# Copies of the next head's projections by DMA alone, and an older output stage, in a fused attention and graph-convolution kernel

## The chip, the cores and the metric

The kernel runs on one core of one Trainium2 chip. The metric is device time in microseconds (us), the median of several runs. Before the change it is 823.62 us, the median of three (823.29 to 823.69).

## The reference

A graph of 2048 nodes with 256 features passes an attention block with 8 heads of width 64 and then a graph convolution, each behind a layernorm with a ReLU, each added to its input. `adj` is a 2048 x 2048 matrix of zeros and ones.

```python
h = maximum(layernorm(x), 0)
mask = maximum(adj, eye)
q, k, v = h @ Wqs, h @ Wks, h @ Wvs                 # per head, 2048 x 64
s = q @ k.T * 64 ** -0.5 + 0.01 * eye - 1e16 * (1 - mask)
x = x + sum over heads of softmax(s) @ v @ Wo
h = maximum(layernorm(x), 0)
dis = (adj.sum(axis=1) + 1e-8) ** -0.5
x = x + (dis[:, None] * adj * dis[None, :]) @ h @ W.T + b
```

## The kernel before

**Precision.** Matmuls take fp16 operands. A value that must keep more bits is split into a high fp16 part and a low one (the rest, a subtraction), and a product is summed from the parts. So many operations come in pairs, "high" and "low".

**Heads and steps.** The loop over heads is written out on each engine, and each head has 16 steps (`s` from 0 to 15 in the code). The last head goes on to step 32: from step 16 on its steps carry the output stage. Each engine works through its own list of instructions in that order and waits on semaphores. The order is that of the loops' bodies with a few tables, so where a call stands in the body settles what is queued behind what.

**Two ways through a head.** Half of the query rows (8 tiles of 128) go the "row" way, half the "column" way.
- A row tile, one every two steps: TensorE forms the scores of 128 queries by 2048 keys in two halves (line 1240), VectorE drains each half with mask and maximum (line 938), ScalarE takes the exponential (line 669) and then the high part, GpSimd subtracts for the low part in two halves of 128 x 1024 (`row_low`, line 598), SyncE issues DMA transposes, one for the high part (line 468) and two for the low (line 474), and TensorE weighs the values with what they bring (lines 1280 to 1282). A row passes from one of these stages to the next within seven steps; the table `LATER` puts the last row two steps later. VectorE then scales and keeps the result (line 961).
- The column way: TensorE forms scores turned over, two tiles of 128 keys by 512 queries, in every step (lines 1313 to 1315), ScalarE takes the exponential and the high part (lines 748 and 752), the low part is subtracted by GpSimd in even steps (line 627) and by VectorE in odd ones (line 1122), and TensorE weighs the values (line 1336 and its neighbours). It needs each query's maximum ahead of the head: the "max" tiles of the *next* head, two halves each, are formed from step 7 on (line 1226) and drained by VectorE (line 921).

**The packs.** A head's projections leave TensorE in two halves of 1024 columns, at steps 0 and 3 of the head before. VectorE splits each into `split_hi` and `split_lo` (128 x 1024, queries in partitions 0 to 63, keys in 64 to 127). Scores need them put together in other partitions, in the four tiles kA, kB, qA and qB of the buffer `packs`: six copies of 64 x 1024 fp16 (128 KB) per half. For head 0 VectorE makes four and GpSimd two. For heads 1 to 7 VectorE makes three (`pack`, lines 875 to 877, at steps 1 and 4), and SyncE issues DMAs for three (`pack_second`, lines 496 to 498, at steps 2 and 5). So the copies for heads 1 to 7 are made within heads 0 to 6. The "max" tile of step 7 is the first to read them: TensorE waits there for both kinds. GpSimd has a wait for VectorE's copies too, at step 5.

**SyncE's queue.** Nearly all DMAs are issued by SyncE from one list: the transposes above, the mask rows that stream from DRAM (line 461, 128 x 2048), the copies, the finished heads on their way to DRAM (line 484) and, in the last head, their way back.

**The output stage.** At steps 16 to 31 of the last head each of the 16 row tiles is split into high and low parts (`split_heads`: high part by VectorE, line 1024; low part of the first four by VectorE, line 1027, of the rest by GpSimd, line 630), turned by TensorE (line 1364), multiplied with Wo, and added to x by VectorE. Behind every four tiles stand the layernorm's scales, ScalarE's `normalise`, the high part (`high_g`, ScalarE, line 735) and the low part (`low_g`, VectorE, line 1059) of the normalised rows. The aggregation with `adj` (`group_into`, line 1385) takes groups of four row tiles for four blocks of columns of `adj`; four of these sixteen pieces lie inside the loop (`IN_LOOP`, steps 26, 27, 30 and 31), the rest behind it. Before it can read a block of `adj`, VectorE turns that block back from a mask to zeros and ones in four pieces (`restore`, table `RESTORE`, and `RESTORE_DIAG` for its diagonal).

Of the kernel before, what the change touches and what calls it, by code (L numbers as in the profile page):

```python
# [11 lines left out]
OUT_STEP = 16  # L12
# [40 lines left out]
def adj_preln_kernel(nc, x, adj, Wks, Wqs, Wvs, Wo, W1, b1, out):  # L53
# [56 lines left out]
    R_LAST = NR * (H - 1)  # L110

    LATER = {RT - 2: 0, RT - 1: 2}
# [50 lines left out]
    with ctx:  # L163
# [54 lines left out]
        def packs_moved(h, i): return 48 * (2 * (h - 1) + i)  # L218
# [174 lines left out]
        row_lo_dve = sem("row_lo_dve")  # L393
# [6 lines left out]
        o_lo_dve = sem("o_lo_dve")  # L400
# [17 lines left out]

        def wait_row_low(eng, r, half):

            if r < R_LAST:
                eng.wait_ge(row_lo, 2 * r + 1 + half)
            elif half == 0:
                eng.wait_ge(row_lo, R_LAST + r + 1)
            else:
                eng.wait_ge(row_lo_dve, r - R_LAST + 1)

        @block.sync
        def _(sp):
# [40 lines left out]
            def turn_low(r):  # L470

                for half in range(2):
                    wait_row_low(sp, r, half)
# [13 lines left out]
            def pack_second(h, i):  # L487
# [88 lines left out]
        def _(pool):  # L576
# [41 lines left out]
            for h in range(H):  # L618
                for s in range(ST if h < H - 1 else LAST_STEPS):
                    n = h * ST + s  # L620
                    if h < H - 1 and s == 5:
                        pool.wait_ge(packs_ready, 2 * h + 4)
# [5 lines left out]
                    for k in splits_at(s) if h == H - 1 and s >= OUT_STEP + OUT_BUFS - OUT_AHEAD else ():  # L628
# [5 lines left out]
            for n in range(NB):  # L634
                pool.wait_ge(g_norm, 2 * n + 2)
# [6 lines left out]
        def _(act):  # L642
# [29 lines left out]
            def row_high(r):  # L672

                act.wait_ge(row_exp, r + 1)
                if r >= 2:
                    for half in range(2):
                        wait_row_low(act, r - 2, half)
# [39 lines left out]
            def normalise(n, half):  # L717
# [4 lines left out]
                for u in range(half * TB // 2, (half + 1) * TB // 2):  # L722
# [4 lines left out]

            def high_g(n):

                act.wait_ge(g_norm, 2 * n + 2)  # L730
                if n < 2:
                    act.wait_ge(o_lo_dve, 2 * n + 2)
                else:
                    act.wait_ge(o_lo_pool, 2 * n + 2 - OUT_BUFS)
# [3 lines left out]
            for h in range(H):  # L738
                for s in range(ST if h < H - 1 else LAST_STEPS):
# [17 lines left out]
                    if s == 19:  # L757
# [9 lines left out]
                    if s in (22, 26, 30):  # L767
                        for half in range(2):
                            normalise((s - 22) // 4, half)
# [3 lines left out]
            for half in range(2):  # L773
                normalise(3, half)
            high_g(3)
# [5 lines left out]
        def _(dve):  # L781
# [82 lines left out]
            def pack(h, i, second):  # L864

                n, par = job("proj", h, i), h % 2
                cols = slice(i * HALF, (i + 1) * HALF)
                if not second:
                    dve.wait_ge(aux_done, n + 1)
                    if i == 0 and h == 1:  # L870
                        masks_stored(dve)
                        dve.wait_ge(maskT_filled, 2 * NCT)
                    if i == 0 and h > 1:
                        dve.wait_ge(scores_ready, (h - 1) * ST)
                    v.tensor_copy(kA(par)[0:64, cols], split_hi[64:128, :])
                    v.tensor_copy(kA(par)[64:128, cols], split_hi[64:128, :])
                    last = v.tensor_copy(qA(par)[0:64, cols], split_hi[0:64, :])
                    if h >= 1:
                        last.then_inc(packs_ready, 1)
                        dve.wait_ge(packs_ready, 2 * h + i + 1)  # L880
                else:
                    v.tensor_copy(qA(par)[64:128, cols], split_lo[0:64, :]).then_inc(packs_ready, 1)
                    dve.wait_ge(packs_ready, 2 * h + i + 1)

            PACK_AT = {1: (0, False), 4: (1, False)}

            def drain(kind, h, i):
# [3 lines left out]
                if kind == "proj":  # L891
                    if h >= 1 or i > 0:
                        dve.wait_ge(packs_ready, 2 * h + i)
                        if h == 0:
                            dve.wait_ge(packs_half, 2 * i)
                        elif h > 1 or i > 0:
                            dve.wait_ge(packs_dma, packs_moved(h, i))
                        else:
                            dve.wait_ge(packs_half, 4)
# [30 lines left out]
                elif kind == "row":  # L930
# [5 lines left out]
                    if r >= 2:  # L936
                        wait_row_low(dve, r - 2, half)
# [562 lines left out]
```

## Time and profile before

| | |
|---|---|
| median of 3 runs | 823.62 us (823.29 to 823.69) |
| the profiled execution | 823.99 us |
| its span on the core | 822.3 us |
| TensorE busy | 738.1 us, 90% of the span |
| VectorE busy | 648.7 us, 79% |
| ScalarE busy | 592.2 us, 72% |
| GpSimd busy | 440.4 us, 54% |
| DMA queue of SyncE (q1) | 335,456 packets, 161.65 MB, 91.1% of 16 engines' span |

The profile follows one execution. Its span runs from the first to the last instruction of the core; the execution's own time is 1.7 us longer. An engine's busy time leaves out waits. A row of a timeline gives start and duration in us, the engine, the line in the kernel's file, the operation, the tiles it writes and reads, and in brackets how long the engine had stood idle ahead of it and what ended that. PE is TensorE, DVE VectorE, ACT ScalarE, POOL GpSimd, SPq the queue of SyncE. A DMA share of 1 is 16 DMA engines busy all the time; the record also has shares a little above 1.

### The profile page before, as it was taken

The numbers are of one execution on the slowest core, as the hardware profiler recorded it, in microseconds if no ns is written. First come the engines' busy times: TensorE is split into PE (matmuls) and PEld (weight loads), VectorE is DVE, ScalarE is ACT, GpSimd is POOL, SyncE is SP. The second block draws the span as 40 slices with busy tenths as digits, with TensorE's granted clock in tenths as the row PEclk, the third lists the DMA queues.
The fourth block names the chain that finished last, engine by engine and source line by source line (L and its number), as shares of the span: only waits on it lengthen the run. The fifth ranks groups of instructions, "written<-read, shape, count | busy, mean of one in ns | idle before, by whom it ended". The sixth has DMA issues, their size and how long they took to land.

```text
span 822.3 us, 22737 instructions
## 1 busy us (share of the span) xinstructions
PE 738.1 (90%) x9572; PEld 471.9 (57%) x9572; DVE 648.7 (79%) x1224; ACT 592.2 (72%) x558; POOL 440.4 (54%) x221
## 2 busy tenths in 40 slices
PE   2558889999999999999999999999989878889898
PEld 2334456556655766565667565655656546765456
DVE  7897888898789888898887898889777888785502
ACT  5876688878877788778788788877877779454110
POOL 1100576767667776676676767766766446244100
PEclk9878999999999999999999999999999999799999
DMA  9998799999989999999999999999999998964002
GB/s 278 389 422 293 222 199 186 204 194 209 200 195 201 206 196 206 200 185 219 198 206 192 203 197 213 193 206 192 231 206 184 185 209 170 231 136 72 0 26 77
DMA packets 335558, 163.11 MB, mean 198 GB/s; under 512 B 308960, under 2 KB 318048, under 8 KB 333408
## 3 DMA queue, kind: packets, MB, share of 16 engines
q1 hardware_dynamic: 335456, 161.65, 91.1%
q8 instruction: 76, 1.25, 0.7%
q14 instruction: 26, 0.21, 0.1%
HBM read 70.65 MB, written 14.16 MB: 103 GB/s over the span
## 4 chain that ended last, share of the span: by engine, by line
PE 58%; DVE 21%; DMA 6%; SPq 5%; issue 5%; ACT 2%; POOL 2%; DVEq 0%; ACTq 0%; POOLq 0%
DVE work L938 6%; DMA work<-work 6%; PE aux_ps L1207 5%; PE aux_ps L1226 5%; PE scores_ps L1313 4%; PE scores_ps L1314 4%; PE scores_ps L1315 4%; PE aux_ps L1240 4%; PE aux_ps L1244 4%; DVE aux_ps L921 4%; PE aux_ps L1385 3%; PE acc_ps L1282 3%; SPq L468 3%; PE acc_ps L1280 3%; PE acc_ps L1281 3%
## 5 line engine op out<-in xcount | busy, mean ns | idle before, releaser
L598 POOL TENSOR_TENSOR work<-work 128x1024 f16<-128x1024 f32 x120 | 257.9, 2167 | 66.9 <-DMA work<-work 58.3
L627 POOL TENSOR_TENSOR work<-work 128x1024 f16<-128x1024 f32 x64 | 149.6, 2338 | 151.8 <-ACT work L752 144.1
L748 ACT ACTIVATE work<-scores_ps 128x1024 f32<-128x1024 f32 x128 | 130.3, 1018 | 109.4 <-PE scores_ps L1315 105.3
L921 DVE CUSTOM_DVE_ANT_0 aux_ps<-aux_ps,masks 128x1024 f32<-128x1024 f32 x120 | 146.5, 1232 | 42.9 <-PE aux_ps L1226 42.7
L938 DVE CUSTOM_DVE_ANT_0 work<-aux_ps,masks 128x1024 f32<-128x1024 f32 x128 | 155.8, 1217 | 14.5 <-POOL work L598 7.3
L752 ACT ACTIVATE work<-work 128x1024 f16<-128x1024 f32 x128 | 135.3, 1057 | 11.9 <-ACT work L748 0.4
L1336 PE MATMUL acc_ps<-values,work 128*128 128x65 f16 x1024 | 121.2, 194 | 7.5 <-DVE hT L961 3.3
L669 ACT ACTIVATE work<-work,row_shift 128x2048 f32<-128x2048 f32 x64 | 127.2, 1987 | 0.0
L1340 PE MATMUL acc_ps<-values,work 128*128 128x65 f16 x1024 | 121.7, 196 | 0.0
L679 ACT ACTIVATE work<-work 128x2048 f16<-128x2048 f32 x64 | 121.2, 1894 | 0.0
L1338 PE MATMUL acc_ps<-values,work 128*128 128x64 f16 x1024 | 121.0, 193 | 0.0
L1336 PEld LDWEIGHTS acc_ps<-values,work 128*128 128x128 f16 x1024 | 97.7, 99 | 33.2 <-issue 8.3
L1338 PEld LDWEIGHTS acc_ps<-values,work 128*128 128x128 f16 x1024 | 96.6, 97 | 21.0 <-issue 0.8
L1226 PE MATMUL aux_ps<-packs 128*128 128x512 f16 x256 | 79.7, 394 | 28.2 <-DVE row_max L938 14.2
L1280 PE MATMUL acc_ps<-values,work 128*128 128x64 f16 x1024 | 102.0, 193 | 3.1 <-DVE masks L961 2.7
L1240 PE MATMUL aux_ps<-packs 128*128 128x512 f16 x256 | 97.9, 382 | 6.2 <-DVE cmax L921 6.2
L1282 PE MATMUL acc_ps<-values,work 128*128 128x64 f16 x1024 | 102.2, 195 | 0.0
L1281 PE MATMUL acc_ps<-values,work 128*128 128x64 f16 x1024 | 102.1, 194 | 0.0
L1280 PEld LDWEIGHTS acc_ps<-values,work 128*128 128x128 f16 x1024 | 95.4, 99 | 11.2 <-issue 4.1
L1281 PEld LDWEIGHTS acc_ps<-values,work 128*128 128x128 f16 x1024 | 94.8, 97 | 7.4 <-issue 0.3
L1313 PE MATMUL scores_ps<-packs 128*128 128x512 f16 x256 | 97.8, 382 | 1.3 <-ACT mask_T L662 0.8
L1244 PE MATMUL aux_ps<-packs 65*128 65x512 f16 x256 | 98.2, 384 | 0.0
(169 smaller groups left out, 1421.8 us busy)
## 6 DMA issues: line engine op xcount, KB each, us to landing
masks<-mask_rows SPq DMA_DIRECT2D x83, 512.0 KB, 4.5
work<-in_adj_dram SPq DMA_DIRECT2D x16, 1024.0 KB, 9.2
mask_rows<-packs SPq DMA_DIRECT2D x8, 512.0 KB, 7.0
mask_rows<-masks SPq DMA_DIRECT2D x8, 512.0 KB, 6.6
packs<-split_lo SPq DMA_DIRECT2D x28, 128.0 KB, 2.7
heads_kept<-head_out SPq DMA_DIRECT2D x28, 128.0 KB, 4.3
work<-work SPq DMA_TRANSPOSE x192, 4.4
work<-in_x_dram SPq DMA_DIRECT2D x4, 512.0 KB, 5.4
```

The lines of the kernel that those rows point to most:

```text
L598: g_.tensor_tensor(row_lo_sb[:, cols], row_prob(r)[:, cols], row_hi_sb(r)[:, cols], ALU.subtract).then_inc(row_lo, 1)
L627: g_.tensor_tensor(prob_lo(n), prob(s), prob_hi(n), ALU.subtract).then_inc(lo_pool, 1)
L752: a.activation(prob_hi(n), prob(s), ACT.Copy).then_inc(hi_done, 1)
L921: v.tensor_tensor_reduce(out=aux_flat(n), in0=aux_flat(n), in1=rows[:, half * HALF:(half + 1) * HALF], scale=1.0, scalar=-3e38, op0=ALU.ad ...
L938: v.tensor_tensor_reduce(out=row_prob(r)[:, cols], in0=aux_flat(n), in1=mask_rows("row", h, t)[:, cols], scale=1.0, scalar=-3e38, op0=ALU. ...
L1240: m.matmul(ps[:, c, :], qA(par)[:, q:q + P], kA(par)[:, k0:k0 + QB], start=True, stop=False)
L1244: last = m.matmul(ps[:, c, :], qB(par)[0:65, q:q + P], kB(par)[0:65, k0:k0 + QB], start=False, stop=True)
L1280: m.matmul(dst, turned_hi(r)[:, t, :], values[:, par, t, KD:2 * KD], start=(t == 0), stop=False)
L1281: m.matmul(dst, turned_hi(r)[:, t, :], values[:, par, t, 0:KD], start=False, stop=False)
L1313: m.matmul(dst, kA(par)[:, k], qA(par)[:, q], start=True, stop=False)
L1336: m.matmul(acc(b)[:, u, 0:KD + 1], prob_hi(n)[:, cols], values[:, par, t, KD:VW], start=(t == 0 and u == 0), stop=False, skip_group_check= ...
L1338: m.matmul(acc(b)[:, u, 0:KD], prob_hi(n)[:, cols], values[:, par, t, 0:KD], start=False, stop=False, skip_group_check=True)
```

## The change

The copies: for heads 1 to 7 all six copies of a half are DMAs, issued by SyncE at steps 2 and 5. VectorE's `pack` is left for head 0 alone, where all is as before. GpSimd's wait at step 5 goes, and TensorE and VectorE wait for 96 per half on the DMAs' semaphore (six DMAs, 16 each) and no longer for VectorE's copies.

The output stage, on each engine:
- GpSimd makes both halves of a row's low part in the last head too (before, VectorE made the second half, line 1116), and the low parts of all 16 tiles of heads (before, of the last 12).
- VectorE splits the first three tiles at step 15 and the fourth at step 16 (before, the first at step 15 and the next three at step 16); `low_g` is one step earlier (23, 27, 31); the pieces of `adj` are restored by another table, and those of its block 0 behind the loop; the degree's root is refined at step 17 and not 20.
- ScalarE normalises four tiles and takes their high part in one step (22, 26, 30), where the high part had a step of its own (23, 27, 31).
- TensorE weighs the last row of the last head two steps earlier (`LATER` is empty), and the four pieces of aggregation in the loop stand two steps earlier (24, 25, 28, 29).

```diff
-    LATER = {RT - 2: 0, RT - 1: 2}
+    LATER = {}
...
     def splits_at(s):
-        return [k for k in range(NT) if max(OUT_STEP + k - OUT_AHEAD, OUT_STEP - (k == 0)) == s]
+        if s == OUT_STEP - 1:
+            return range(OUT_AHEAD)
+        return [k for k in range(OUT_AHEAD, NT) if OUT_STEP + k - OUT_AHEAD == s]
...
-    RESTORE = {7: [(2, 0)], 9: [(2, 1)], 11: [(2, 2)], 13: [(2, 3)], 19: [(3, 0)], 20: [(3, 1)], 21: [(3, 2)], 22: [(3, 3)],
-               27: [(0, 0)], 28: [(0, 1)], 29: [(0, 2)], 30: [(0, 3)]}
-    RESTORE_DIAG = {18: 2, 24: 3, 32: 0}
+    RESTORE = {9: [(2, 0)], 10: [(2, 1)], 11: [(2, 2)], 12: [(2, 3)], 19: [(3, 0), (3, 1)], 20: [(3, 2), (3, 3)]}
+    RESTORE_DIAG = {18: 2, 22: 3}
...
-        def packs_moved(h, i): return 48 * (2 * (h - 1) + i)
+        def packs_moved(h, i): return 96 * (2 * (h - 1) + i)
...
+                sp.dma_start(kA(par)[0:64, cols], split_hi[64:128, :]).then_inc(packs_dma, 16)
+                sp.dma_start(kA(par)[64:128, cols], split_hi[64:128, :]).then_inc(packs_dma, 16)
+                sp.dma_start(qA(par)[0:64, cols], split_hi[0:64, :]).then_inc(packs_dma, 16)
                 sp.dma_start(qB(par)[0:64, cols], split_hi[0:64, :]).then_inc(packs_dma, 16)
                 sp.dma_start(kB(par)[0:64, cols], split_lo[64:128, :]).then_inc(packs_dma, 16)
                 sp.dma_start(qA(par)[64:128, cols], split_lo[0:64, :]).then_inc(packs_dma, 16)
...
-                for half in range(2 if r < R_LAST else 1):
+                for half in range(2):
...
-                    if h < H - 1 and s == 5:
-                        pool.wait_ge(packs_ready, 2 * h + 4)
...
-                    if s in (23, 27, 31):
-                        high_g((s - 23) // 4)
+                        normalise((s - 22) // 4)
...
-                    if not last and s in PACK_AT:
-                        pack(h + 1, *PACK_AT[s])
...
+            for k in range(NT // TB):
+                restore(0, k)
+            restore_diag(0)
             scales(3)
...
                     if i == 0:
-                        pe.wait_ge(packs_ready, 2 * h + 2)
+                        pe.wait_ge(packs_ready, 2)
                         if h >= 1:
                             pe.wait_ge(packs_dma, packs_moved(h + 1, 0))
...
-            IN_LOOP = {26: (0, 0), 27: (1, 0), 30: (0, 1), 31: (1, 1)}
+            IN_LOOP = {24: (0, 0), 25: (1, 0), 28: (0, 1), 29: (1, 1)}
```

The diff says little of what stands ahead of what; two places in the instruction lists show it.

First SyncE's list around the second half of a head's copies (steps 4 to 7). Line 468 is the transpose of a row's high part, line 474 (twice) that of its low part, line 461 a mask row from DRAM. Before:

```order
L474 DMA_TRANSPOSE work<-work 128x8x128 [waits row_lo] x2
L461 DMA masks<-mask_rows 128x2048 [waits aux_done]
L468 DMA_TRANSPOSE work<-work 128x16x128 [waits row_weighed,row_hi]
L496 DMA packs<-split_hi 64x1024 [waits aux_done]
L497 DMA packs<-split_lo 64x1024
L498 DMA packs<-split_lo 64x1024
L461 DMA masks<-mask_rows 128x2048 [waits aux_done]
L474 DMA_TRANSPOSE work<-work 128x8x128 [waits row_lo] x2
```

After (the same lines are 462, 449 and 456 there):

```order
L462 DMA_TRANSPOSE work<-work 128x8x128 [waits row_lo] x2
L449 DMA masks<-mask_rows 128x2048 [waits aux_done]
L456 DMA_TRANSPOSE work<-work 128x16x128 [waits row_weighed,row_hi]
L484 DMA packs<-split_hi 64x1024 [waits aux_done]
L485 DMA packs<-split_hi 64x1024
L486 DMA packs<-split_hi 64x1024
L487 DMA packs<-split_hi 64x1024
L488 DMA packs<-split_lo 64x1024
L489 DMA packs<-split_lo 64x1024
L449 DMA masks<-mask_rows 128x2048 [waits aux_done]
L462 DMA_TRANSPOSE work<-work 128x8x128 [waits row_lo] x2
```

The copies stand at the same place, behind the same transpose of a high part and its two waits, but there are six; the mask row and the next row's low transposes stand behind all of them.

Then GpSimd's list at the end of the last head, where the column way's subtractions (line 627) end and the splitting of the output stage (line 630) begins. Before:

```order
L627 TENSOR_TENSOR work<-work 128x1024 [waits hi_done]
L598 TENSOR_TENSOR work<-work 128x1024 [waits lo_turned0_1,row_hi]
L598 TENSOR_TENSOR work<-work 128x1024 [waits lo_turned0_0,row_hi]
L630 TENSOR_TENSOR masks<-hT,masks 128x512 [waits o_hi_ready] x4
L630 TENSOR_TENSOR masks<-masks 128x512 [waits o_hi_ready] x8
```

After (the lines are 616, 589 and 619):

```order
L616 TENSOR_TENSOR work<-work 128x1024 [waits hi_done]
L589 TENSOR_TENSOR work<-work 128x1024 [waits lo_turned0_1,row_hi]
L589 TENSOR_TENSOR work<-work 128x1024 [waits lo_turned1_1]
L619 TENSOR_TENSOR masks<-hT,masks 128x512 [waits o_hi_ready] x4
L589 TENSOR_TENSOR work<-work 128x1024 [waits lo_turned0_0,row_hi]
L589 TENSOR_TENSOR work<-work 128x1024 [waits lo_turned1_0]
L619 TENSOR_TENSOR masks<-hT,masks 128x512 [waits o_hi_ready] x4
L619 TENSOR_TENSOR masks<-masks 128x512 [waits o_hi_ready] x8
```

Each row of the last head now takes two subtractions on GpSimd, and the low parts of the first four tiles, which VectorE made before, stand between the second-last row and the last.

## Rows read from the trace of the kernel before

**Rows 1.** The page: busy time, share, instructions; DMA share in 40 slices.

```profile
PE 738.1 (90%) x9572; PEld 471.9 (57%) x9572; DVE 648.7 (79%) x1224; ACT 592.2 (72%) x558; POOL 440.4 (54%) x221
...
DMA  9998799999989999999999999999999998964002
```

**Rows 2.** Busy time by stretch (us), a middle head; clock, DMA share, GB/s.

```profile
311.50:388.80 77.30, 75.39 (x1100) 48.01 (x1097) 67.00 (x117) 63.22 (x57) 52.74 (x24) 1.00 1.05 203
```

**Rows 3.** Waits of TensorE, 156 to 605 us: total us, times, longest.

```profile
PE aux_ps L1226 <- DVE row_max L938: 10.0, 11, 1.6
```

**Rows 4.** SyncE in order of time, two heads: start, us, line, what.

```profile
263.10 0.60 SPq L498 DMA_DIRECT2D packs<-split_lo  x1
...
336.78 3.07 SPq L468 DMA_TRANSPOSE work<-work  x1
339.90 0.59 SPq L496 DMA_DIRECT2D packs<-split_hi  x1
...
341.17 0.60 SPq L498 DMA_DIRECT2D packs<-split_lo  x1
```

**Rows 5.** TensorE's first tile for the next head; landing of line 498.

```profile
266.72 0.61 PE L1226 MATMUL aux_ps<-packs 128*128 128x512 f16 x2 [0.78 <-DVE row_max L938]
...
344.05 0.60 PE L1226 MATMUL aux_ps<-packs 128*128 128x512 f16 x2 [0.77 <-DVE row_max L938]
...
DMA to landing us min/median/max: 2.3/2.3/2.3
```

**Rows 6.** VectorE's copies of one half, in order of time.

```profile
335.68 0.92 DVE L875 COPY packs<-split_hi 64x1024 f16<-64x1024 f16 x1
336.61 0.42 DVE L876 COPY packs<-split_hi 64x1024 f16<-64x1024 f16 x1
```

**Rows 7.** GpSimd behind the copies, in order of time; its wait in brackets.

```profile
337.54 4.22 POOL L598 TENSOR_TENSOR work<-work 128x1024 f16<-128x1024 f32 x2 [1.23 <-DVE packs L877]
```

**Rows 8.** Waits of TensorE, head 0 (80 to 112 us).

```profile
PE acc_ps L1336 <- DVE work L1122: 1.8, 1, 1.8
PE aux_ps L1226 <- DVE row_max L938: 1.3, 2, 0.8
```

```profile
457.40:459.00 1.60, 0.04 (x1) 0.00 (x0) 1.59 (x3) 1.37 (x1) 1.60 (x1) 1.00 0.70 131
459.10:462.40 3.30, 3.30 (x68) 2.47 (x69) 1.98 (x4) 1.96 (x2) 3.30 (x3) 1.00 0.54 174
639.40:642.40 3.00, 0.03 (x1) 0.03 (x2) 3.00 (x4) 1.41 (x2) 0.63 (x1) 1.00 1.09 268
644.10:647.40 3.30, 3.30 (x31) 1.92 (x28) 2.94 (x4) 3.14 (x3) 0.98 (x1) 0.50 1.32 131
```

**Rows 10.** Waits of TensorE, last head and output stage (621 to 765 us).

```profile
PE aux_ps L1364 <- DVE masks L1027: 3.7, 1, 3.7
PE acc_ps L1336 <- DVE hT L961: 3.3, 1, 3.3
PE aux_ps L1240 <- DVE cmax L921: 3.0, 1, 3.0
PE acc_ps L1280 <- DVE masks L961: 2.7, 1, 2.7
PE scores_ps L1385 <- DVE hT L1059: 2.5, 1, 2.5
```

**Rows 11.** VectorE, GpSimd, ScalarE, last head and output stage, by time.

```profile
671.37 1.23 DVE L1116 TENSOR_TENSOR work<-work 128x1024 f16<-128x1024 f32 x1 [2.66 <-DMA work<-work]
...
710.82 1.15 POOL L630 TENSOR_TENSOR masks<-hT,masks 128x512 f16<-128x512 f32 x1 [2.42 <-DVE masks L1024]
...
729.04 1.04 ACT L735 ACTIVATE hT<-work 128x1024 f16<-128x1024 f32 x1
```

**Rows 12.** GpSimd and VectorE at one moment of head 0.

```profile
87.46 2.13 POOL L627 TENSOR_TENSOR work<-work 128x1024 f16<-128x1024 f32 x1 [2.28 <-ACT work L752]
...
87.52 3.15 DVE L1122 TENSOR_TENSOR work<-work 128x1024 f16<-128x1024 f32 x1
```

More of the change, by code:

```diff
@@ L417, in adj_preln_kernel @@
         NC = 7
[L419 to L426, printed above, removed]
         @block.sync
@@ L472, in turn_low @@
                 for half in range(2):
-                    wait_row_low(sp, r, half)
+                    sp.wait_ge(row_lo, 2 * r + 1 + half)
                     sp.dma_start_transpose(turned_lo(r)[:, half * MP:(half + 1) * MP, :],
@@ L627, in _ @@
                         g_.tensor_tensor(prob_lo(n), prob(s), prob_hi(n), ALU.subtract).then_inc(lo_pool, 1)
-                    for k in splits_at(s) if h == H - 1 and s >= OUT_STEP + OUT_BUFS - OUT_AHEAD else ():
+                    for k in splits_at(s) if h == H - 1 else ():
                         pool.wait_ge(o_hi_ready, k + 1)
@@ L675, in row_high @@
                 if r >= 2:
-                    for half in range(2):
-                        wait_row_low(act, r - 2, half)
+                    act.wait_ge(row_lo, 2 * (r - 1))
                     act.wait_ge(hi_turned[r % 2], 16 * (r // 2))
@@ L715, in block_roots, with normalise @@
                 a.activation(root[:, cols], ve[:, cols], ACT.Sqrt).then_inc(root_ready, 1)
-            def normalise(n, half):
+            def normalise(n):
                 act.wait_ge(rstd_ready, 3 + n)
@@ L721, in normalise @@
                     act.wait_ge(g_ready, n - 1)
-                for u in range(half * TB // 2, (half + 1) * TB // 2):
+                for u in range(TB):
                     k = GROUPS[n] * TB + u
@@ L726, in normalise @@
                 last.then_inc(g_norm, 1)
[L728 to L734, printed above, removed]
+                act.wait_ge(g_norm, n + 1)
+                act.wait_ge(o_lo_pool, 2 * n + 2)
                 a.activation(g_split[:, n * TB:(n + 1) * TB, 0, :],
@@ L756, in _ @@
                         row_high(r)
-                    if s == 19:
+                    if s == ST:
                         act.wait_ge(var_ready, 3)
@@ L767, in _ @@
                     if s in (22, 26, 30):
-                        for half in range(2):
-                            normalise((s - 22) // 4, half)
-                    if s in (23, 27, 31):
-                        high_g((s - 23) // 4)
+                        normalise((s - 22) // 4)
             block_roots(3)
-            for half in range(2):
-                normalise(3, half)
-            high_g(3)
+            normalise(3)
             for q in range(NB):
@@ L862, in mask_here, with pack @@
                     dve.wait_ge(mask_loaded[n % STREAMS], 16 * (n // STREAMS + 1))
-            def pack(h, i, second):
-                n, par = job("proj", h, i), h % 2
+            def pack(i):
                 cols = slice(i * HALF, (i + 1) * HALF)
[L868 to L885, printed above, removed]
+                dve.wait_ge(aux_done, job("proj", 0, i) + 1)
+                v.tensor_copy(kA(0)[0:64, cols], split_hi[64:128, :])
+                v.tensor_copy(kA(0)[64:128, cols], split_hi[64:128, :])
+                v.tensor_copy(qA(0)[0:64, cols], split_hi[0:64, :])
+                v.tensor_copy(qA(0)[64:128, cols], split_lo[0:64, :]).then_inc(packs_ready, 1)
+                dve.wait_ge(packs_ready, i + 1)
             def drain(kind, h, i):
@@ L891, in drain @@
                 if kind == "proj":
[L892 to L899, printed above, removed]
+                    if h == 0:
+                        dve.wait_ge(packs_ready, i)
+                        dve.wait_ge(packs_half, 2 * i)
+                    elif h > 1 or i > 0:
+                        dve.wait_ge(packs_dma, packs_moved(h, i))
+                    else:
+                        dve.wait_ge(packs_half, 4)
                     link(v.tensor_scalar(split_hi[:, :], aux_flat(n), 1.0 / WS, None, ALU.mult))
@@ L936, in drain @@
                     if r >= 2:
-                        wait_row_low(dve, r - 2, half)
+                        dve.wait_ge(row_lo, 2 * (r - 2) + 1 + half)
                     v.tensor_tensor_reduce(out=row_prob(r)[:, cols], in0=aux_flat(n), in1=mask_rows("row", h, t)[:, cols],
@@ L988, in _ @@
                 if first[0] == "proj":
-                    pack(0, first[2], False)
-                    pack(0, first[2], True)
+                    pack(first[2])
             BUILT = ((3, 4, 5), (6, 7), (8, 9, 10), (11,), (12,), (13,), (14,), (15,))
@@ L1062, in restore @@
             def restore(b, k):
-                if b >= CB0:
-                    dve.wait_ge(scores_ready, (H - 1) * ST + (b - CB0) * MP + 2 * k + 2)
-                elif k == 0:
-                    dve.wait_ge(adj_turned[b], 16 * TB)
+                if k == 0:
+                    if b < CB0:
+                        dve.wait_ge(adj_turned[b], 16 * TB)
+                    else:
+                        dve.wait_ge(scores_ready, (H - 1) * ST + (b - CB0 + 1) * MP)
                 part = (mask_T0 if b < CB0 else mask_T)[:, k * TB:(k + 1) * TB, b % 2 * QB:(b % 2 + 1) * QB]
@@ L1130, in _ @@
                         keep_row(r)
-                    for r in rows_at(n, TO_LOW):
-                        if r >= R_LAST:
-                            row_low(r)
                     for one in jobs[0:1]:
```

29 lines of the change are left out of this document (7 added, 22 removed).

## The prediction

> **What bounds the kernel now.** I read the page first. TensorE is busy for 90% of the span, and the 16 DMA engines for 9 tenths or more of nearly every slice up to the last quarter [rows 1]. So two resources are nearly full, and the question for every edit is which of them it loads. Next the busy times by head. A middle head takes 77.3 us, TensorE is busy for 75.39 of them, VectorE for 67.00, and the DMA share is 1.05 [rows 2]. TensorE's own waits then say who holds it up: over six heads (156 to 605 us) its longest entry is 11 waits, 10.0 us in all, at line 1226 for VectorE's drain of a row tile (line 938) [rows 3]. So in the heads TensorE is the bound, and VectorE costs it about 1.7 us a head. In the last head and the stage behind it the picture turns: single waits of 2.5 to 3.7 us, all for VectorE [rows 10].
>
> **The change, edit by edit.** The sum is made against the profiled execution, 823.99 us, which stands 0.37 above the median of the runs.
>
> *1. Copies, heads 1 to 6.* VectorE loses three copies per half, one of 0.92 us (it began while GpSimd was in an operation) and two of 0.42 [rows 6]: 1.8 us, twice a head. SyncE gains three DMAs per half at about 0.64 us of issue each, from start to start [rows 4]. Nobody waits long for the first half. The second half is different. SyncE can't start it earlier: its transpose at 336.78 waited for TensorE (the row sum of that step), and the copies stand behind that transpose. Today the copies are issued at 339.90, 340.53 and 341.17, and the last lands 2.3 us after its issue, at 343.5 [rows 4, 5]. TensorE's first tile for the next head reads what they bring, starts at 344.05, and had waited 0.77 us for VectorE [rows 5]. So the copies are early by 0.6 us. With six copies the last issue is 3 x 0.64 = 1.9 us later, at 343.1, and lands at 345.4. TensorE then stands still from about 343.0 (its 0.77 us wait, and another 0.3 us, are gone with the copies) to 345.4, and starts 1.3 us later than today. VectorE's 1.8 us are worth nothing there, since the wait for the landing ends last. In the head with more room, the copies' last issue is 3.62 us ahead of TensorE's tile and not 2.88 [rows 4, 5], so 0.6 us is lost. I take 1.3 for each of six heads: **+7.9 us**. Bounds: 0 (the landing never ends last) and 6 x 1.9 = 11.4 (no room at all).
>
> *2. The clock behind these stalls.* TensorE's stall in front of the tile grows from 0.77 us to some 2.4. Behind a stall of 1.6 us, just ahead of 459, the clock stayed at 2.4 GHz; behind one of 3.0 us, which ended at 642.4, the stretch from 644.1 to 647.4 ran at 1.2 GHz [rows 9, 10]. Half speed for 3.4 us costs a bound TensorE 1.7 us. The stalls I forecast lie between the two rows; I take four of the six as followed by half clock: **+6.8 us**, bounds 0 and 10.2.
>
> *3. Copies, head 0.* Here VectorE is on the path: TensorE waits 1.8 us for VectorE's subtraction of line 1122 and twice, 1.3 us in all, for row tiles [rows 8]. The copies go ahead of both. The copies' landing holds the gain down as above, though there is more room. I take **-2.5 us**, bounds -3.1 (both rows) and 0.
>
> *4. GpSimd's wait.* It costs GpSimd 1.23 us a head [rows 7]. Behind it GpSimd's next work needs the turned low parts, which arrive through the same SyncE queue that now carries 1.9 us more. I take 0: what the wait gave up, the later transposes take. If that cover is gone, 1.2 us of GpSimd, not of TensorE.
>
> *5. Last head.* GpSimd now makes both halves of a row's low part, 2.1 us each, and VectorE's eight subtractions of line 1116 go. These make VectorE stand in line for a DMA (2.66 us in one row [rows 11]) with the work that TensorE needs behind it, and three of TensorE's waits there, 3.3, 3.0 and 2.7 us, have this ahead of them [rows 10]. All returned would be -9.0; nothing if the loop of transpose, landing and subtraction sets the pace of the rows, which the DMA share of 1.05 speaks for. I take a third, **-3.0 us**. The second half on GpSimd ends about 0.9 us later than on VectorE (2.1 against 1.23); it is in the third.
>
> *6. Output stage.* The first transposes wait today 3.7 us for VectorE [rows 10]; then they wait for GpSimd, whose list has two row halves (4.2) and three parts of 1.15 us [rows 11] ahead: up to +1.2. The high part (1.04 us [rows 11]) moves in front of a head copy that TensorE needs, three times: up to +3.1. The group behind the loop no longer waits 2.5 us for VectorE [rows 10], and the aggregation starts two steps sooner. The restores of block 0, now behind the loop, I take as hidden, since TensorE needs that column block third. I take **-1.0 us**, bounds -2.5 and +4.3.
>
> Sum: 7.9 + 6.8 - 2.5 + 0 - 3.0 - 1.0 = +8.2 us. 823.99 + 8.2 = 832.2 for a profiled execution, 831.8 against the median of 823.62.
>
> **One rule weighed.** A subtraction of line 1122 took 3.15 us where a GpSimd subtraction had begun just ahead of it [rows 12]; the like of it on line 1116 takes 1.23 [rows 11]. So 1.92 us were lost. The Trainium skill (SBUF — State Buffer, Who interferes with whom) says that a VectorE instruction with two inputs in SBUF and a GpSimd one that reads SBUF exclude each other for a whole instruction, and the trace agrees. It speaks against edit 5, where GpSimd is busy for longer: by it the sum would rise by 1.92 us for each subtraction of the last head that falls behind a GpSimd half. I keep the sum as it is, because in the middle heads GpSimd makes both halves already and TensorE is still the bound [rows 2].
>
> **The rivals.**
> - *Faster (0.20).* The stalls of TensorE in the last head all go (-9.0 where I took -3.0), and no half clock follows in the heads (0 where I took 6.8): 831.8 - 6.0 - 6.8 = 819.0. It decides where the last head returns more than the copies cost, that is from about 7.9 - 2.5 - 1.0 = 4.4 us up. For it: VectorE is named in each of those waits. Against: the rows need their transposes whoever subtracts.
> - *No half clock (0.18).* The copies cost 7.9 but the clock stays: 831.8 - 6.8 = 825.0. For it: the 1.6 us stall cost no clock [rows 9].
> - *The DMA queue becomes the bound (0.12).* Three more copies of 128 KB per half lie ahead of every turned row, in engines that have no room (share 1.05 [rows 2]). If the 1.9 us of either half go through to the rows, a head costs 3.8 and not 1.3: 831.8 + 6 x 2.5 = 846.8. Against: SyncE stood waiting for TensorE ahead of 336.78, so the first half is caught up there.
> - *VectorE shut out (0.08).* GpSimd's second halves meet half of the eight subtractions of line 1122 in the last head: 4 x 1.92 = 7.7, so 831.8 + 7.7 = 839.5.
> That the change doesn't do what it says can be left out: the instruction lists show six copies on SyncE and none on VectorE.
>
> **How the numbers follow.** The forecast, 831.8, has 0.42; its own bounds run from 826 to 838. A measurement of this kernel can tell about 0.2%, 1.6 us, from no change. Faster by that: 0.20, the first rival. Within it: 0.09, the half of the second that ends below 825.2. Slower: the rest, 0.71. For 8 in 10 the range takes in the forecast, the second and the fourth rival and most of the first: 817 to 842; the DMA rival and the low end of the first are left out.
>
> **What would show it.** In the changed profile, TensorE's wait at the "max" tile of step 7 (two tiles, once a head) is 2 to 2.5 us, released by the DMA of the packs and not by VectorE's row drain; the step is wrong if that wait is 0.8 or less, or still VectorE's. Half clock shows behind that tile in about four heads of the six. A head takes about 79.5 us and not 77.3. VectorE's busy time per head falls by 3.6 us. In the last head TensorE's waits of 3.0 and 3.3 us are gone or smaller; if they are as long, now for GpSimd, edit 5 is wrong.

## The result and the profile after

The changed kernel takes **839.86 us** (median of four, 839.5 to 841.77); the kernel before took 823.45 in the runs beside it (821.79 to 823.69). The ratio is 1.0205 (95% interval 1.0173 to 1.0236): 16.4 us slower. The forecast was 8.2 us slower, and the range, 817 to 842, holds the time.

The page of the changed kernel, its engines and its DMA share [rows 1]:

```profile
PE 737.8 (88%) x9486; PEld 479.0 (57%) x9572; DVE 622.0 (74%) x1170; ACT 592.6 (71%) x558; POOL 455.7 (54%) x233
...
DMA  9997999999989999989999999999999999982002
```

VectorE lost 26.7 us of work, TensorE is busy for as long as before in sum (6.7 us longer in heads 1 to 6, 5.8 shorter behind them), and the span is 16 us longer (838.3). Where the time lies shows when heads are measured from VectorE's first row drain of a head to that of the next. Head 0 fell from 79.2 to 77.1 us, heads 1 to 6 together rose from 470.3 to 493.6 (**+23.3**), and from the last head's first drain to the end the kernel went from 198.3 to 193.2 (**-5.1**). The +23.3 are 16.6 us more of idle time and 6.7 more of busy time of TensorE.

The busy times by stretch, a middle head from its projection to the next [rows 2]:

```profile
316.50:398.10 81.60, 77.11 (x1094) 49.94 (x1100) 62.02 (x111) 63.32 (x57) 51.47 (x24) 0.96 1.01 199
```

VectorE has 4.98 us less to do, but the head takes 4.3 us more, and the mean clock is 0.96. The waits of TensorE over heads 1 to 6 [rows 3]:

```profile
PE aux_ps L1175 <- DMA packs<-split_lo: 23.3, 6, 5.4
PE aux_ps L1175 <- DVE row_max L901: 4.7, 6, 1.7
```

Once a head TensorE waits for the copies, 3.9 us in the mean. In one head, on SyncE and on TensorE [rows 4, 5]:

```profile
260.25 1.49 SPq L449 DMA_DIRECT2D masks<-mask_rows  x1
261.84 3.33 SPq L456 DMA_TRANSPOSE work<-work  x1
265.22 0.60 SPq L484 DMA_DIRECT2D packs<-split_hi  x1
...
268.42 0.60 SPq L489 DMA_DIRECT2D packs<-split_lo  x1
...
270.84 0.38 PE L1175 MATMUL aux_ps<-packs 128*128 128x512 f16 x1 [3.30 <-DMA packs<-split_lo]
```

The transpose ahead of the copies takes 3.33 us to issue, and SyncE comes to it from a mask row with a gap of 0.1 us. In the kernel before, the mask row ahead of the transpose at 336.78 [rows 4] leaves a gap of 2.7 us:

```profile
333.49 0.58 SPq L461 DMA_DIRECT2D masks<-mask_rows  x1
```

In the mean of heads 1 to 5 that gap was 2.7 us before and the transpose's issue 2.2; now they are 0.4 and 3.3. Seen from the head's first row drain, again in the mean of these five heads, the last copy is issued at 34.27 us and not 31.35, and TensorE's first tile starts at 36.95 and not 34.70.

Behind the stall, another head by stretches [rows 9]: the stall, then twice 3.4 us.

```profile
429.20:433.30 4.10, 0.01 (x1) 0.01 (x1) 1.06 (x4) 1.34 (x1) 1.74 (x1) 0.88 0.92 222
433.30:436.70 3.40, 3.38 (x29) 2.03 (x30) 1.31 (x2) 1.02 (x1) 0.54 (x1) 0.50 1.17 260
436.70:440.10 3.40, 3.40 (x56) 2.78 (x54) 0.60 (x1) 3.04 (x3) 3.40 (x2) 0.65 0.57 181
```

The granted clock is 0.50, that is 1.2 GHz, for 5.8 us behind the stall. All seven stalls (2.9 to 5.4 us, one in each of heads 0 to 6) are followed by such a stretch, of 3.4 to 5.9 us. In the last head and the output stage TensorE's waits are [rows 10]:

```profile
PE aux_ps L1323 <- ACT split_lo L697: 6.3, 3, 2.7
PE aux_ps L1310 <- POOL masks L619: 6.0, 1, 6.0
PE acc_ps L1229 <- DVE masks L924: 3.9, 2, 2.7
PE acc_ps L1285 <- DVE work L1073: 1.8, 2, 0.9
```

The wait of 3.0 us in the last head is gone and that of 3.3 is down to 1.0 us; that of 2.7 us (for `masks`) is still there. The first transposes of the output stage wait 6.0 us, now for GpSimd.

### The profile page after: what moved, and what is told of

It is laid out like the page before. It is cut to its first block, busy times and chain, and to the rows that moved or that the text cites. A ratio compares the mean times of both kernels' runs of the same rounds, so it can differ in the third digit from the quotient of the medians.

```text
span 838.3 us, 22569 instructions
## 1 busy us (share of the span) xinstructions
PE 737.8 (88%) x9486; PEld 479.0 (57%) x9572; DVE 622.0 (74%) x1170; ACT 592.6 (71%) x558; POOL 455.7 (54%) x233
## 4 chain that ended last, share of the span: by engine, by line
PE 58%; DVE 11%; DMA 8%; SPq 7%; issue 5%; POOL 5%; ACT 4%; another core or an unknown queue 0%; DVEq 0%; POOLq 0%; ACTq 0%
PE aux_ps L1175 6%; DMA work<-work 4%; PE aux_ps L1189 4%; PE scores_ps L1263 4%; POOL work L589 4%; PE scores_ps L1262 4%; PE aux_ps L1193 4%; PE aux_ps L1156 4%; PE acc_ps L1231 3%; DVE work L901 3%; PE aux_ps L1331 3%; PE acc_ps L1229 3%; PE acc_ps L1230 3%; PE scores_ps L1264 3%; DMA packs<-split_lo 3%
## 5 line engine op out<-in xcount | busy, mean ns | idle before, releaser
L589 POOL TENSOR_TENSOR work<-work 128x1024 f16<-128x1024 f32 x128 | 271.8, 2144 | 66.8 <-DMA work<-work 66.6
L616 POOL TENSOR_TENSOR work<-work 128x1024 f16<-128x1024 f32 x64 | 145.6, 2275 | 154.4 <-ACT work L734 154.2
L1175 PE MATMUL aux_ps<-packs 128*128 128x512 f16 x256 | 81.9, 404 | 46.5 <-DMA packs<-split_lo 26.3
L1287 PE MATMUL acc_ps<-values,work 128*128 128x64 f16 x1024 | 121.2, 194 | 0.0
L1285 PEld LDWEIGHTS acc_ps<-values,work 128*128 128x128 f16 x1024 | 98.1, 100 | 29.5 <-issue 5.4
L1229 PE MATMUL acc_ps<-values,work 128*128 128x64 f16 x1024 | 108.7, 198 | 5.2 <-DVE masks L924 3.9
L1231 PE MATMUL acc_ps<-values,work 128*128 128x64 f16 x1024 | 108.8, 200 | 0.0
L1230 PE MATMUL acc_ps<-values,work 128*128 128x64 f16 x1024 | 108.6, 199 | 0.0
L1287 PEld LDWEIGHTS acc_ps<-values,work 128*128 128x128 f16 x1024 | 96.7, 97 | 20.8 <-issue 0.2
L1229 PEld LDWEIGHTS acc_ps<-values,work 128*128 128x128 f16 x1024 | 99.4, 103 | 14.4 <-issue 7.9
L1230 PEld LDWEIGHTS acc_ps<-values,work 128*128 128x128 f16 x1024 | 98.9, 101 | 8.2 <-issue 1.8
L1263 PE MATMUL scores_ps<-packs 65*128 65x512 f16 x256 | 98.9, 386 | 0.0
```

Of the source, the lines that this page charges most:

```text
L589: g_.tensor_tensor(row_lo_sb[:, cols], row_prob(r)[:, cols], row_hi_sb(r)[:, cols], ALU.subtract).then_inc(row_lo, 1)
L616: g_.tensor_tensor(prob_lo(n), prob(s), prob_hi(n), ALU.subtract).then_inc(lo_pool, 1)
L1175: last = m.matmul(ps[:, c, :], qA(par)[:, q:q + P], kA(par)[:, k0:k0 + QB], start=True, stop=True)
L1229: m.matmul(dst, turned_hi(r)[:, t, :], values[:, par, t, KD:2 * KD], start=(t == 0), stop=False)
L1230: m.matmul(dst, turned_hi(r)[:, t, :], values[:, par, t, 0:KD], start=False, stop=False)
L1231: last = m.matmul(dst, turned_lo(r)[:, t, :], values[:, par, t, KD:2 * KD], start=False, stop=(t == NT - 1))
```

## The experiments

The kernel before varied by up to 1% to either side of its median on these chips, so each kernel is held against runs of the kernel before on its own chip, and the ratios count; differences in us are worked out from them, on some 824 us. The first four were chosen on the trace above: theory 1 says that the whole loss is the copies' late landing in SyncE's order, with the half clock behind it; its rivals are that the output stage has a part in it, and that the copies are too much load wherever they stand.

**1 and 2. The two halves of the change.** First the copies alone: into the kernel before went the six DMAs, VectorE's `pack` for head 0 only, and no wait on GpSimd. Then the output stage alone, with the copies of before.

> The kernel before with the new copies alone (six DMAs per half, none by VectorE for heads 1 to 7, no wait on GpSimd); the output stage stays as it was. Theory 1 (the copies cost it all: heads 1 to 6 were 23.3 us longer in the changed kernel, head 0 was 2.0 shorter, the last head and the output stage 5.2 shorter): 823.5 + 21.3 = 844.8, within 842 to 847, and TensorE waits 3 to 5.4 us for the DMA of the packs once a head. Rival (the copies cost what the prediction summed, 7.9 + 6.8 - 2.5 = 12.2, and the rest comes from the output stage): 835.7.

> The changed kernel with the copies of before (three by DMA and three by VectorE, GpSimd waits); the output stage is the older one. Theory 1: 823.5 - 5.2 = 818.3, within 817 to 820, and the heads take 77.3 us. Rival (the output stage carries what the copies' forecast left over): 823.5 + 4.2 = 827.7.

Copies alone: 845.98 us, ratio 1.0257 (1.0213 to 1.0301), +21.2 us. Output stage alone: 817.78, ratio 0.9935 (0.990 to 0.997), -5.4 us. The two add up to +15.8 of 16.4. Both are where theory 1 puts them: all of the loss is the copies', and the output stage is a gain.

**3. The copies earlier.**

```diff
+                    if h < H - 1 and s == 5:
+                        pack_second(h + 1, 1)
                     for r in rows_at(g, TO_TURN_HI):
                         turn_high(r)
-                    if h < H - 1 and s in (2, 5):
-                        pack_second(h + 1, s // 5)
+                    if h < H - 1 and s == 2:
+                        pack_second(h + 1, 0)
```

> The changed kernel, but SyncE issues the second half's six copies ahead of the transpose of the row's high part of the same step, and not behind it. Theory 1, as queue order (the copies land late since they stand behind a transpose of 3.3 us): the last copy is issued 3.3 us sooner, TensorE's wait at the first max tile falls from 3 to 5.4 us to under 1, no half clock follows, and the heads fall to 77 us or less: 839.9 - 23.3 = 816.6, within 813 to 821. Rival (it is the load: three more copies of 128 KB per half in full DMA engines cost the time wherever they stand): 832 or more, with the wait moved to the row's weighing.

833.88 us, ratio 1.0111 (1.006 to 1.0162). The last copy is issued at 29.7 us of the head, and the wait for the copies fell from 26.3 us (seven heads) to 5.3, but only some 8 us came back, about a third of what the copies cost: the rival was nearer. The longest waits of TensorE, 95 to 640 us:

```profile
PE aux_ps L1177 <- DVE row_max L903: 21.1, 16, 2.5
PE aux_ps L1177 <- DMA packs<-split_lo: 5.3, 4, 1.8
```

and one of VectorE's, 160 to 620 us:

```profile
DVE work L903 <- POOL work L591: 23.9, 12, 4.4
```

TensorE waits for VectorE's row drains, these for GpSimd's low parts (23.9 us; over the same stretch 3.3 in the changed kernel and 7.3 in the kernel before), and GpSimd for the low part's transposes (59.9 us; 48.6 and 40.9). The copies now delay the rows, and TensorE by way of them; the rival's sign, the wait at the row's weighing, did not show. So theory 1 falls as far as it was the order alone, and theory 2 takes its place, argued from these waits: the rows' way through SyncE's list, the DMA engines and GpSimd has no slack, and three more copies per half cost time in it by themselves.

**4. The stall filled.** TensorE works through its wait, so that the clock stays up.

```diff
                         if h >= 1:
+                            for c in range(10):
+                                m.matmul(ps[:, c % 2, :], hT[:, 0, 0, 0:P], hT[:, 0, 0, 0:QB], start=True, stop=True)
                             pe.wait_ge(packs_dma, packs_moved(h + 1, 0))
```

> The changed kernel; ahead of its wait for the packs TensorE does ten matmuls of 128 x 512 into the PSUM buffer that it is about to fill, whose results nobody reads. They fill 2.1 us or more of the stall. Clock theory (a part of each head's loss is the half clock behind the stall: the mean clock of a head was 0.96 and not 1.00, and TensorE's busy time was 1.2 us longer): the clock stays at 2.4 GHz, 7 heads give back 1.2 to 2.5 us each: 839.9 - 8.4 to 17.5 = 822 to 832. Rival (the half clock costs nothing, since the engine is held up by others right behind the stall): 839.9 within 1.5.

841.79 us, ratio 1.0216 (1.0163 to 1.0269): no gain. Behind the copies the clock did stay, as in the head that was shown above with 0.50:

```profile
432.00:440.00 8.00, 7.88 (x119) 5.22 (x120) 6.06 (x10) 6.68 (x7) 4.74 (x3) 1.00 1.11 237
```

In steps 6 to 8 (from the drain of row tile 3 to that of tile 4) heads 1 to 6 are 14.4 us shorter in sum than in the changed kernel, 2.4 each, as the clock theory has it. But from tile 6 to the next head's first they are 13.2 longer, and VectorE's row drains wait 9.9 us for GpSimd and not 3.3 (7.3 in the kernel before). In three of the six heads the half clock now comes at the head's end, from 75 to 78 us on (0.50 for 3.4, 3.4 and 6.8 us). What TensorE gains at the stall it gives back at the head's end, waiting for rows. The half clock is real, and yet its price did not come back when it alone was removed.

**5. Another queue.** The added three copies are issued by ScalarE at steps 2 and 5 of its list (`act.dma_start`, three times, behind a wait for the projection's drain), the others by SyncE.

> The changed kernel with the three added copies of each half issued by ScalarE and not by SyncE (at steps 2 and 5 of its own list). Queue theory (what the copies cost is their place in SyncE's one queue, 1.9 us per half that the rows' transposes behind them lose): the heads fall back to 77 to 78 us, 818 to 822. Load theory (the 16 DMA engines are full, and 768 KB more per head cost their time whoever issues them): the heads stay at 80 us or more, 832 to 840.

845.13 us, ratio 1.0244 (1.021 to 1.0277): the queue theory falls. SyncE issues its last copy at 32.9 us of the head, earlier than in the changed kernel, and TensorE's first tile starts at 38.3, later. ScalarE was not late with its three (issued at 25 to 32 us of the head, in each head ahead of SyncE's); SyncE's land behind them, one after the other. The trace's page gives the median time from issue to landing:

```profile
packs<-split_hi ACTq DMA_DIRECT2D x42, 128.0 KB, 4.6
packs<-split_lo SPq DMA_DIRECT2D x28, 128.0 KB, 4.8
```

In the changed kernel it is 2.7 for SyncE's last two. The Trainium skill (DMA: Bandwidth & Descriptors, Issuing engines are not separate DMA queues) says that DMAs started by different engines end on the same 16 DMA engines, so that a second issuer saves issue time alone; the trace agrees, with 4.8 us.

**6 and 9. The first half alone.** Six DMAs for the first half; for the second, three by DMA and three by VectorE at step 4. In the ninth GpSimd has its wait at step 5 again.

```diff
+                    if h < H - 1 and s == 5:
+                        pool.wait_ge(packs_ready, 3 + h)
```

> The changed kernel with six DMAs for the first half only; the second half's copies are made as before, three by DMA and three by VectorE at step 4. Step 1 of the prediction, which gave the first half no cost as SyncE stands waiting for TensorE behind it: 818 to 821. Theory 2 (the rows' way through SyncE's queue and the DMA engines has no slack, so each half costs by itself): 826 to 832.

> The kernel with six DMAs for the first half alone (838.5 in the sixth experiment), and GpSimd waits again at step 5 until VectorE has made its copies of the second half. In the sixth experiment single copies of VectorE took 2.26 us and not 0.42, where a GpSimd subtraction ran beside them, and TensorE stalled 2.4 to 4.2 us behind them in three heads of five. Theory (GpSimd and VectorE shut each other out): the copies take 0.42 again, the stall is gone: 824 to 831, and what stays above 817.8 is the first half's own price on SyncE. Rival (the first half's load itself costs it all): 836 or more.

Without the wait 838.51 us, ratio 1.0178 (1.015 to 1.0206); with it 825.41, ratio 1.0023 (0.9994 to 1.0052). The sixth run had mixed two things: its loss was mostly GpSimd's missing wait. The first half's own price is 1.0023 against 0.9935, 0.9% or 7 us (2 to 13 by the intervals).

**10. The second half alone.** Six DMAs for the second half; the first as before, three by VectorE at step 1.

> The changed kernel with six DMAs for the second half only; the first half's copies are made as before (three by VectorE at step 1). The prediction's step 1, which has the cost all in the second half: TensorE's wait of about 2 us for the DMA at the first max tile and half clock behind it, about 817.8 + 14.7 = 832.5. Theory 2 (both halves load the queue, and the second's transpose takes 3.3 us only because of the first half's backlog): the last copy is issued 1.9 us later than before and not 3.0; 822 to 828.

837.77 us, ratio 1.0164 (1.0121 to 1.0207): 2.3% or 19 us above the second experiment. SyncE in one head:

```profile
345.44 1.69 SPq L456 DMA_TRANSPOSE work<-work  x1
347.17 1.23 SPq L485 DMA_DIRECT2D packs<-split_hi  x1
...
351.02 0.60 SPq L490 DMA_DIRECT2D packs<-split_lo  x1
```

Here the gap ahead of the transpose (2.9 us) and its issue (2.2) are those of before, in the mean of heads 1 to 5; the last copy is issued 2.1 us later than before and TensorE's tile starts 1.6 later. This is the prediction's step 1 almost to the number (1.9 and 1.3), and the total worked out from it, 832.5, is 5 us short. Set beside the trace of the second experiment, heads 1 to 6 are 14.2 us longer (14.7 were taken); 2.2 more lie in head 0 and 4.4 behind head 6, where the two kernels are the same, and why stays open. Theory 2 had the copies' issue right (1.9 us later) and the total, 822 to 828, too low: the second half alone makes the larger part.

**7 and 8. Issue or bytes.** To the kernel of the second experiment, with all its copies, three more DMAs per half are added, small (1 KB) and whole (128 KB).

```diff
+                for u in range(3):
+                    sp.dma_start(spare_dram[6 * (h - 1) + 3 * i + u], split_hi[0:16, 0:32]).then_inc(packs_dma, 16)
```

> The kernel with the older output stage and the copies of before (817.8 in the second experiment), and SyncE issues three more DMAs ahead of each half's three, of 16 x 32 fp16 (1 KB) from the split to a spare place in DRAM that nobody reads; VectorE still makes its copies. Queue theory (the issue takes SyncE's time, 0.64 us each): 817.8 + 12 to 22 = 830 to 840. Load theory (only the bytes count): 817.8 to 821.

> As the kernel with three small extra DMAs per half, but whole ones: 64 x 1024 fp16 (128 KB) from the split to DRAM. Both theories: 835 to 842, about what the changed kernel takes; nothing of VectorE's relief is in it. If the cost needed that TensorE waits for these very copies, and not only their load: under 825, as the copies that TensorE reads come 1.9 us later but the rest is as before.

Small: 833.38, ratio 1.0102 (1.0074 to 1.013), 1.7% above the second experiment. Whole: 841.49, ratio 1.0193 (1.0158 to 1.0228), 2.6% above. So about two thirds of the cost is three more DMAs in the list whatever they carry, and a third is the bytes (the intervals leave 1.0% to 2.3% for the small ones and 1.9% to 3.3% for the whole ones). Neither theory of the fifth experiment is enough by itself. The eighth kernel takes what the changed one takes (1.0193 and 1.0205), though VectorE still makes its copies in it: that VectorE was relieved of them bought nothing that these runs can tell. The comparison is by size alone, as the extra DMAs write to DRAM and the copies do not.

**11. GpSimd's wait alone.** The kernel of the second experiment without `pool.wait_ge(packs_ready, 2 * h + 4)` at step 5.

> The kernel with the older output stage and the copies of before (817.8 in the second experiment), without GpSimd's wait for VectorE's copies at step 5. The prediction's step 4 (1.2 us of GpSimd, none of TensorE): 817 to 819. Theory (the wait keeps GpSimd's subtraction out of VectorE's copies, 0.42 us each that become 2.26): TensorE stalls 2 to 4 us behind them in some of the heads, 823 to 830.

849.92 us, ratio 1.032 (1.0282 to 1.0359): 32 us above the second experiment, more than any theory gave. VectorE, GpSimd and TensorE in one head:

```profile
268.94 0.92 DVE L849 COPY packs<-split_hi 64x1024 f16<-64x1024 f16 x1
269.88 2.27 DVE L850 COPY packs<-split_hi 64x1024 f16<-64x1024 f16 x1
272.16 2.25 DVE L851 COPY packs<-split_hi 64x1024 f16<-64x1024 f16 x1
...
269.54 4.59 POOL L586 TENSOR_TENSOR work<-work 128x1024 f16<-128x1024 f32 x2
...
275.79 0.40 PE L1203 MATMUL aux_ps<-packs 128*128 128x512 f16 x1 [4.00 <-DVE cmax L895]
```

With the wait the second and third copy take 0.42 us [rows 6]; without it each waits out one of GpSimd's two subtractions, in every head, and TensorE stands still for 4.0 us (5.0 in head 0, 29.0 in seven heads); each of these stalls brings a stretch of 3.4 to 6.8 us at a granted clock of 0.50. The Trainium skill (SBUF — State Buffer, Who interferes with whom) says that VectorE's copies can use ports that GpSimd shares, and that whoever comes second is blocked for the whole instruction; the trace agrees, with 2.25 us for 0.42.

**12 and 14. The last head, apart.** The kernel before with both halves of the low part on GpSimd in the last head too; and the older output stage with everything but that.

> The kernel before, in which GpSimd makes both halves of a row's low part in the last head too; nothing else is changed. The last head's rows were 6.1 us nearer to its start in the changed kernel. If this edit alone is what does it: 824 - 6 = 818. The prediction's step 5 (a third of the stalls): 821. Rival (the output stage's other edits do it): 824 or above, with TensorE's waits of 3.0 and 3.3 us still there.

> The kernel with the older output stage and the copies of before (ratio 0.9935 in the second experiment), but VectorE makes the second half of a row's low part in the last head, as before. If the edits add up (older stage 0.9935, low part alone 0.9877): 0.9935 / 0.9877 = 1.006, 5 us slower than before. The prediction's step 6 (-1.0 us): 0.999. If the older stage is good by itself: 0.9935 again.

The low part alone: **813.36 us**, ratio 0.9877 (0.9841 to 0.9913), -10.1 us and faster than both kernels. The rest: 829.13, ratio 1.0027 (0.9988 to 1.0066). TensorE's longest waits from 615 us on, in the twelfth:

```profile
PE aux_ps L1361 <- ACT split_lo L703: 6.5, 4, 2.6
PE aux_ps L1348 <- DVE masks L1021: 4.4, 2, 3.3
PE scores_ps L1369 <- DVE hT L1053: 2.5, 1, 2.5
```

and from 619 us on in the fourteenth, with VectorE's half back:

```profile
PE acc_ps L1324 <- DVE hT L950: 6.0, 1, 6.0
PE aux_ps L1349 <- POOL masks L630: 4.3, 1, 4.3
...
PE aux_ps L1228 <- DVE cmax L910: 3.5, 1, 3.5
```

The stalls for `hT` (0.9 us and less are left in the twelfth) and `cmax` go with VectorE's half and come back with it. Of the 9.0 us of the three waits of [rows 10] 7.3 are gone.

**13. The wait back in the changed kernel.** VectorE takes the reciprocal of a 128 x 1 tile at the end of step 4, and GpSimd waits for it at step 5.

> The changed kernel, and GpSimd waits at step 5 again until VectorE has reached the end of step 4 (there VectorE does one small operation on a 128 x 1 tile that nothing else uses). The prediction's step 4 (the wait is worth nothing here): ratio to the kernel before 1.0205 as the changed kernel, within 0.4%. If GpSimd's earlier start is part of the changed kernel's loss, as it was with VectorE's copies: 1.012 or less. If the wait costs the rows by itself: 1.025 or more.

840.87 us, ratio 1.0189 (1.0147 to 1.0231): the same as without. Where VectorE makes no copies, the wait is worth nothing that these runs can tell.

## Why the prediction came out at half

The sign, the place (the first max tile of step 7) and the releaser (the DMA of the packs) were as forecast; the sum was half of what came. That the range holds the time is luck: it went up to 842 for the forecast's own bounds and the fourth rival, and left out the DMA rival, which came nearest in its mechanism. The copies were to cost 7.9 + 6.8 - 2.5 = 12.2 us and cost 21.2; the last head and the output stage were to give 4.0 and gave 5.4.

- **Step 1, copies of heads 1 to 6, failed.** "Nobody waits long for the first half" was the wrong sentence. SyncE's gap ahead of the second half's transpose [rows 4] was read as slack that takes up the first half's 1.9 us for nothing. It shrank from 2.7 to 0.4 us, and the transpose's issue grew from 2.2 to 3.3. So the last copy came 2.9 us later and not 1.9, TensorE's tile 2.25 and not 1.3. In head 6 the transpose's issue took 5.4 us and the tile came 5.5 later. Over heads 1 to 6 the tile's delays add up to 16.7 us and TensorE's idle time rose by 16.6, where the step took 7.9 and held 11.4 for its upper bound. The tenth experiment, where the first half is left alone, shows the step's own numbers (2.1 and 1.6); the ninth prices the first half, taken at nothing, at 7 us (2 to 13). What in the queue makes the transpose's issue longer wasn't measured by itself; it was long wherever more had been issued ahead of it, by SyncE (3.2 us with the small extra DMAs) or by ScalarE (3.3 in the fifth experiment, though SyncE's gap was 2.4 there).
- **Step 2, the clock, had about the right size, in part by luck, and was not a term of its own.** TensorE's busy time rose by 6.7 us over heads 1 to 6, where 6.8 was taken. But all six stalls had half clock behind them, not four, and each cost 1.1 us by this measure, not 1.7: the two errors cancel. By the fourth experiment the stretch behind the stalls is worth 14.4. That experiment took the half clock away there and gained nothing in sum: its waits name the rows' way over SyncE, DMA and GpSimd as the next bound. Nor does the length of a stall decide it, as step 2 supposed from two rows. In the tenth experiment (first fence) the clock stayed behind 2.0 us, in the seventh (second) it fell behind 1.8:

```profile
350.46:353.41 2.95, 0.99 (x7) 0.25 (x4) 2.04 (x5) 2.32 (x2) 2.12 (x1) 1.00 0.89 191
353.46:356.86 3.40, 3.40 (x70) 2.56 (x71) 1.32 (x2) 2.03 (x3) 0.12 (x1) 1.00 1.10 286
```

```profile
348.60:351.55 2.95, 1.22 (x12) 0.43 (x8) 2.77 (x5) 2.56 (x2) 2.12 (x1) 1.00 0.79 158
351.60:355.00 3.40, 3.40 (x34) 2.18 (x35) 1.32 (x2) 1.19 (x2) 0.01 (x1) 0.54 1.09 272
```

- **Step 3, head 0:** -2.0 measured, -2.5 taken. The stall for the copies (2.9 us) and the half clock come there too. In the first experiment, whose head 0 is the same, the trace shows -4.5, so this agreement says little.
- **Step 4, GpSimd's wait:** nothing, as taken (thirteenth experiment), though the reason given did not name what the wait is for: it keeps GpSimd out of VectorE's copies, and costs 32 us where it goes and they stay.
- **Step 5, the last head, was mis-sized.** A third of 9.0 was taken, since the DMA share spoke for a loop that sets the rows' pace. Alone the edit gives 10.1 us (7 to 13), with most of the three waits gone. The rows' loop had room there.
- **Step 6, the output stage:** -1.0 us taken, +2.2 (-1 to +5) measured, so rather a loss than the gain that was taken; most of that interval is inside its bounds. The first transposes do wait longer, for GpSimd.
- **The rivals.** "The DMA queue becomes the bound" put 3.8 us of waiting on a head, besides the clock, and TensorE's idle time rose by 2.8; for heads 1 to 6 it makes 29.7 us with the clock, the forecast 14.7, and 23.3 came. The third, fourth and fifth experiments speak for its mechanism, though not as it was told: the first half was not "caught up" (that was the reason given against it), and the second half's copies hold TensorE up directly. "VectorE shut out" named 839.5, almost the measured time, by chance: in the last head eight of VectorE's subtractions took 1.6 to 1.9 us, where before five of them took 1.22; that is 3 us more of VectorE and not 7.7, and TensorE's waits there still fell.

## What to carry to other kernels

Here a queue's idle gap in a full system was not free room but the place where the backlog drained, so price a transfer by what stands behind it in the whole period and not by the gap it falls into. When a wait is removed, ask whether it kept two engines off a shared resource; its own length says nothing of that. And split a change of several parts before it is judged: one line of this one (both halves of the low part on one engine) was worth 10 us by itself, and another part hid it.

## What the runs showed that was not expected

- A copy of 64 x 1024 fp16 by VectorE takes 0.42 us alone and 2.25 beside a GpSimd subtraction, and the loss to the kernel (32 us) was larger than the direct stalls of 4.0 to 5.0 us in seven heads (29.0 us).
- Three more DMAs of 1 KB per half cost 1.7% of the kernel's time, three of 128 KB 2.6%.
- Without its half clock behind the copies the kernel was no faster (841.8 and 839.9 us).
- Moved to ScalarE's issue, the same copies took 4.6 to 4.8 us from issue to landing and not 2.7 to 3.0, and nothing was gained.
